# Column attention with convolution branches: four row tiles for the scores, the last keys turned on the tensor engine, stores on the sync engine

## The chip, the cores and the metric

The kernel runs on one core of a Trainium2 chip, in one launch. The metric is the device time in microseconds (us), lower is better. Three timed runs of the kernel before gave 4137.09, 4142.52 and 4157.9 us; the median is 4142.52.

The engines are TensorE (PE; its weight loads have a row of their own, PEld), VectorE (DVE), ScalarE (ACT), GpSimd (POOL) and SyncE (SP, which only issues transfers here). Each engine works through its own list of instructions, and semaphores tie the lists together. A transfer is issued by SP or ACT and then carried by 16 DMA engines.

## The reference

All data is 32-bit float. The input x has 8 images of 256 channels, 160 rows (H) and 160 columns (W). IC is 32.

```python
q = prelu(bn(conv1x1(x, q_w)))           # 32 channels, and k and val in the same way
qr = q.transpose(0, 3, 2, 1).reshape(B * W, H, IC)
kr = k.transpose(0, 3, 1, 2).reshape(B * W, IC, H)
att = softmax(qr @ kr)                    # per image column: 160 queries x 160 keys
for w, d in ((d1_w, 1), (d2_w, 3), (d3_w, 5)):
    t = relu(bn(conv3x3(val, w, dilation=d)))
    branches.append(att @ t.transpose(0, 3, 1, 2).reshape(B * W, H, IC))
res = concatenate(branches, axis=0).reshape(B, W, H, 3 * IC).transpose(0, 3, 2, 1)
out = prelu(bn(conv1x1(res, o_w)) + x)    # 96 -> 256 channels
```

The concatenation runs over the batch axis before the reshape, so an output image needs attended results of other images. That is why the output projection of an image trails the attention by three images.

## The kernel before, in words

The work goes image by image. An image has two stages.

**Rows stage.** x comes in 16 blocks of two rows from each fifth of the height (`load_rows`, two transfers a block). PE computes q, k and v of a block (`qkv`, L451 and L455), ACT makes the leaky part (L837), DVE joins them (L676, L685). Then PE runs twelve convolution pieces (`conv`, L484), ACT and DVE each keep half of every piece. The 160 columns of an image lie as four groups of 40 on the partitions: partition 32g+c is channel c of column group g.

**Columns stage.** 40 steps u; a step handles the four columns u, 40+u, 80+u and 120+u together. In PE's list of step u stand:
- `scores` of step u+1 (L514): five matmuls of the full array. The moving operand is k_img (128 partitions: four groups of 32 channels), 160 keys wide. The weights are `qdiag`, a block-diagonal spread of q made by POOL (L392), so that each matmul gives 32 queries of each of the four columns. The five results lie in two banks, `lo[:,0]` and `lo[:,1]`.
- `attend` of step u-1 (L539, L543): 40 products of column tiles (128 x 32). The first twenty use the last 32 keys (`pcol` times `t_apart`), the other twenty the first 128 keys (`probT` times `t_main`). They add into `pv_ps`.
- `turn_prob` of step u (L522, L527): transposes of the first 128 keys of the five parts. The last 32 keys are transposed by DVE (`turn_rest`, L729).

DVE takes row maxima (`row_max`, L721), ACT the exponentials (L889), ACT and DVE copy the transposes out of the accumulation banks (L869, L733), DVE divides by the row sums (`normalise`, L738, L742). ACT then issues three stores of the step (`store_attended`, L878) into the internal tensor `attended`. The buffer `obuf` has two turns.

From image 3 on each step also projects one piece of four rows of an earlier image: SP loads `zt` from `attended` and `xbuf` from x (L307, L310), PE transposes zt (`turn_z`, L555), ACT keeps it as `zc` (L896), PE projects in three parts, one bank each (L564), DVE adds xbuf (`residual`, L754), ACT takes the negative part (`negative_part`, L902), DVE finishes (`prelu_out`, L760), ACT issues the store (`store_out`, L882). `zbuf` has two turns.

So there are three columns stages without projection (images 0 to 2, called plain here) and five with it. A last part projects the three images that are left (L611 to L618, L799, L805, L938, L945).

While the last steps of a columns stage run, SP already loads four blocks of the next image (`early_rows`), which wait for `pv_done` since they lie over `t_main`. In the list of SP they stand between the loads for the projection:

```python
for v in range(NCH):
    load_for_proj(k, v, v % 2)
    if prefetch and v >= NCH - EARLY_X - 1 and v < NCH - 1:
        early_rows(b + 1, b, v - (NCH - EARLY_X - 1) + 1)
```

The order on every engine is written out by hand, there is no scheduler.

## Time and profile before

The profiled execution took 4131.93 us, with a span of 4129.9 us on the core.

| Engine | busy us | share of the span |
|---|---|---|
| PE | 3714.8 | 90% |
| PEld | 2835.7 | 69% |
| DVE | 2267.1 | 55% |
| ACT | 1704.7 | 41% |
| POOL | 776.1 | 19% |

HBM traffic is 499.65 MB read and 288.36 MB written. The granted clock of PE is full speed in most of the 40 slices of the span and falls to 0.7 to 0.9 in the last part.

A busy PE is one with a matmul under way; since matmuls are pipelined, the busy share doesn't tell how near the engine is to its peak. The start times of successive groups tell more. In the timeline a row gives the start, the time covered, the engine, line and operands of a merged group, and in square brackets the idle time of the engine before it and what ended it.

### The profile page before, as it was taken

What the parts mean: (1) busy time and instruction counts of PE and PEld (TensorE: products, weight loads), DVE (VectorE), ACT (ScalarE), POOL (GpSimd) and SP (SyncE); (2) the same over time, 40 slices, a digit from 0 to 9 for tenths busy, and PEclk for the clock granted to TensorE, in tenths of its full rate; (3) what the DMA queues carried; (4) which work ended last, traced back from release to release, by engine and by line L of the source; (5) the groups of instructions that cost most, each with busy time, mean ns of one, the idle gap of its engine ahead of it and who ended that gap; (6) DMA issues with size and microseconds to landing.
All of it is one profiled execution on the core that took longest, in us unless ns stands there. A gap on an engine that the chain in (4) does not pass through costs nothing.

```text
span 4129.9 us, 168538 instructions
## 1 busy us (share of the span) xinstructions
PE 3714.8 (90%) x70112; PEld 2835.7 (69%) x70112; DVE 2267.1 (55%) x4084; ACT 1704.7 (41%) x3365; POOL 776.1 (19%) x669
## 2 busy tenths in 40 slices
PE   7998999899899998999989998999989999878887
PEld 3686578468747885578855887568875688655555
DVE  5154335425443775347752576526764277587878
ACT  3253335325333553235532454424543255344444
POOL 0062035005301331023300233003320033100000
PEclk9999999999999999999999999999999999897878
DMA  8124323611533777447773578616785177799999
GB/s 271 39 60 153 130 59 109 209 40 51 162 130 115 255 254 236 137 144 256 261 247 101 169 255 287 236 39 222 252 275 198 52 251 255 232 374 324 375 318 357
DMA packets 571360, 814.45 MB, mean 197 GB/s; under 512 B 67872, under 2 KB 406784, under 8 KB 570624
## 3 DMA queue, kind: packets, MB, share of 16 engines
q1 hardware_dynamic: 356864, 515.44, 38.5%
q10 hardware_dynamic: 213760, 288.39, 20.1%
q8 instruction: 560, 9.18, 0.9%
q14 instruction: 176, 1.44, 0.1%
HBM read 499.65 MB, written 288.36 MB: 191 GB/s over the span
## 4 chain that ended last, share of the span: by engine, by line
PE 45%; DMA 18%; ACTq 11%; DVE 11%; ACT 7%; issue 7%; POOL 0%; SPq 0%; DVEq 0%; POOLq 0%
DMA attended<-obuf 11%; PE lo L484 10%; PE hi L484 10%; ACTq L878 9%; PE hi L451 7%; DVE zbuf L760 6%; PE hi L455 4%; PE lo L514 4%; DMA out<-t_main 4%; PE hi L618 4%; ACT rbuf L902 3%; DMA xa<-x 3%; PE hi L539 3%; ACT zc L896 2%; PE hi L543 2%
## 5 line engine op out<-in xcount | busy, mean ns | idle before, releaser
L564 PE MATMUL hi<-zc,wout 97*128 97x256 f32 (+1 forms) x2400 | 501.3, 360 | 87.5 <-ACT zc L896 85.9
L889 ACT ACTIVATE prob<-lo,nmax 128x160 f32<-128x160 f32 x1600 | 488.0, 400 | 175.1 <-DVE nmax L721 174.8
L869 ACT ACTIVATE probT<-lo 128x512 f32<-128x512 f32 x320 | 191.2, 597 | 856.1 <-PE lo L527 528.2
L564 PEld LDWEIGHTS hi<-zc,wout 97*128 97x128 f32 x2400 | 420.5, 195 | 175.3 <-ACT zc L896 130.6
L514 PE MATMUL lo<-k_img,qdiag 128*128 128x160 f32 x3200 | 508.1, 307 | 29.0 <-POOL qdiag L392 25.0
L392 POOL TENSOR_TENSOR qdiag<-q_img,signed_quarter 128x640 f32<-128x640 f32 x320 | 511.7, 1600 | 8.0 <-PE lo L514 7.9
L402 POOL TENSOR_TENSOR t_apart<-t_rest,quarter 128x388 f32<-128x388 f32 x320 | 267.5, 836 | 1198.3 <-PE hi L543 1198.3
L514 PEld LDWEIGHTS lo<-k_img,qdiag 128*128 128x128 f32 x3200 | 454.3, 194 | 37.7 <-issue 31.6
L484 PE MATMUL hi<-v_img,wconv 32*32 32x320 f32 (+7 forms) x13824 | 413.7, 503 | 27.3 <-issue 26.9
L618 PE MATMUL hi<-k_img,wout 96*128 96x320 f32 x960 | 352.7, 520 | 94.3 <-ACT k_img L938 83.3
L742 DVE TENSOR_TENSOR obuf<-hi,rden 128x480 f32<-128x480 f32 x320 | 210.5, 658 | 410.7 <-DMA attended<-obuf 398.8
L484 PE MATMUL lo<-v_img,wconv 32*32 32x480 f32 (+5 forms) x13824 | 412.2, 505 | 25.2 <-issue 24.2
L837 ACT ACTIVATE leak<-hi,leakbias,alphas 128x400 f32<-128x400 f32 (+1 forms) x384 | 272.2, 712 | 350.6 <-DVE k_img L676 130.3
L539 PE MATMUL hi<-t_apart,pcol 128*32 128x97 f32 x12800 | 342.3, 254 | 62.0 <-DVE probT L733 44.9
L721 DVE TENSOR_REDUCE nmax<-lo 128x3 f32<-128x480 f32 (+1 forms) x640 | 337.0, 567 | 85.6 <-PE lo L514 85.4
L484 PEld LDWEIGHTS hi<-v_img,wconv 32*32 32x32 f32 x13824 | 283.7, 103 | 141.7 <-issue 84.8
L484 PEld LDWEIGHTS lo<-v_img,wconv 32*32 32x32 f32 x13824 | 279.1, 103 | 147.3 <-issue 92.2
L451 PE MATMUL hi<-xa,wqkv 128*32 128x400 f32 x3072 | 307.8, 519 | 55.0 <-issue 22.2
L760 DVE SCALAR_TENSOR_TENSOR zbuf<-rbuf,unleak,zbuf 128x1280 f32<-128x1280 f32 x200 | 309.9, 1550 | 81.8 <-ACT rbuf L902 80.6
L539 PEld LDWEIGHTS hi<-t_apart,pcol 128*32 128x32 f32 x12800 | 272.6, 112 | 109.2 <-issue 83.4
L618 PEld LDWEIGHTS hi<-k_img,wout 96*128 96x128 f32 x960 | 204.0, 223 | 193.9 <-DVE t_main L799 94.0
L543 PE MATMUL hi<-t_main,probT 128*32 128x97 f32 x12800 | 334.2, 250 | 0.0
(75 smaller groups left out, 4256.0 us busy)
## 6 DMA issues: line engine op xcount, KB each, us to landing
xa<-x SPq DMA_DIRECT2D x192, 800.0 KB, 7.6
xbuf<-x SPq DMA_DIRECT2D x200, 640.0 KB, 6.4
out<-zbuf ACTq DMA_DIRECT2D x200, 640.0 KB, 4.9
attended<-obuf ACTq DMA_DIRECT2D x960, 80.0 KB
t_main<-x SPq DMA_DIRECT2D x120, 640.0 KB, 9.7
out<-t_main ACTq DMA_DIRECT2D x120, 640.0 KB, 7.7
t_main<-x SPq DMA_DIRECT2D x64, 800.0 KB, 11.3
zt<-attended SPq DMA_DIRECT2D x200, 240.0 KB, 6.1
```

The source lines that it names most:

```text
L392: pool.tensor_tensor(qdiag[:, m].rearrange("c q (g p) -> c q g p", g=G), q_img[:, u, :].rearrange("c (p q) -> c q p", q=NQ).unsqueeze(2).t ...
L451: mm = pe.matmul(bank[IC * g:IC * g + IC, 0:PXQ], wqkv[:, t, n, :], rows[:, :, :, WG * g:WG * g + WG].rearrange("p n r w -> p r n w"), sta ...
L484: mm = pe.matmul(banks[IC * o:IC * o + IC, g, 0:rows * cols].rearrange("p (r w) -> p r w", r=rows)[:, r0:r1, c0:c1], wconv[IC * g:IC * g + ...
L514: mm = pe.matmul(s_ps[n][:, H * a:H * a + H], qdiag[:, m, q, :], k_img[:, u, :], start=True, stop=True)
L539: pe.matmul(pv_ps[IC * g:IC * g + IC, NV * q:NV * q + NV], pcol[:, m, q, :], t_apart[:, m, g, :], start=(q == 0), stop=False)
L543: mm = pe.matmul(pv_ps[IC * g:IC * g + IC, NV * q:NV * q + NV], probT[:, m, q, IC * g:IC * g + IC], t_main[:, WG * g + u, :], start=False, ...
L564: mm = pe.matmul(pr_parts[n][:, f, :], wout[:, 128 * f:128 * f + 128], zc[:, m, y:z], start=True, stop=True)
L618: pe.matmul(tail_pr[2 * n + f][:, 0:2 * W], wout[0:NB, 128 * f:128 * f + 128], ring_zc[:, m % 2, 2 * W * n:2 * W * n + 2 * W], start=True, ...
L721: dve.tensor_reduce(nmax[:, m, a:z], s_ps[n][:, 0:H * (z - a)].rearrange("p (q j) -> p q j", j=H), AX_X, ALU.max, negate=True).then_inc(ma ...
L760: dve.scalar_tensor_tensor(out=z, in0=rbuf[:, :], scalar=unleak[:, 3:4], in1=z, op0=ALU.mult, op1=ALU.add).then_inc(z_done, 1)
L878: act.dma_start(rows, obuf[:, m, r]).then_inc(att_out[m], 16)
L889: act.activation(prob[:, m, q].rearrange("p (n c) -> p n c", n=NQ), s_ps[n][:, H * a:H * a + H].rearrange("p (c n) -> p n c", n=NQ), ACT.E ...
```

## The change

- Scores: queries 0 to 127 of each column come from four matmuls, one for each column group, with 32 partitions of q and k each (row tiles) and a bank of its own for each (`rows_ps`). The last 32 queries of the four columns still use a block-diagonal matmul. POOL now stages `qs` and a smaller single `qdiag`.
- A part of the scores is now 128 queries of one column (four parts), and a fifth part of 32 queries of each column. Row maxima are three instructions on DVE in place of two.
- Last 32 keys: eight matmuls with column tiles against the identity, behind the transposes, in place of the DVE transpose. ACT keeps the result and the fifth transpose with one copy of 288 columns (`ptail`); DVE's copy of the fifth transpose goes.
- Stores of `attended` and `out` are issued by SP; `obuf` and `zbuf` have three turns.
- Projection: three parts in two banks; the first two ahead of `attend`, the third behind `turn_z` of the next step. `turn_z` writes `lo` banks 1 and 2 beside the scores and stands behind `attend`, ahead of `scores` at the start of the stage.
- Stage ends: the first q of a rows stage uses `lo[:,0]`; PE's wait for `o_kept` stands at the fifth product; ACT and DVE wait later. POOL stages the first q of a columns stage without waiting for the last convolution.

Core of the diff (PE, SP and POOL, then the order on DVE and ACT):

```diff
+                for v in range(2):
+                    load_z(k, v, v)
+                    load_x(k, v, v)
+                load_z(k, 2, 0)
+                for u in range(WG):
+                    if u + 3 < NCH:
+                        load_z(k, u + 3, (u + 3) % 2)
+                    if u > 0:
+                        store_out(k, u - 1)
+                        store_attended(b, u - 1)
+                    if u + 2 < NCH:
+                        load_x(k, u + 2, u % 2)
+                    if prefetch and u >= WG - EARLY_X - 2 and u < WG - 2:
+                        early_rows(b + 1, b, u - (WG - EARLY_X - 2) + 1)
...
-                for s in range(1, EARLY_X + 1):
-                    early_rows(b + 1, b, s)
+                for u in range(WG):
+                    store_attended(b, u)
+                    if u >= WG - EARLY_X - 1 and u < WG - 1:
+                        early_rows(b + 1, b, u - (WG - EARLY_X - 1) + 1)
...
+            def scores(b, u, k=None):
                 U = b * NCH + u
+                pe.wait_ge(exp_done, U * NQ + NQ)
+                if k is not None:
+                    pe.wait_ge(zc_kept, (k * NCH + max(u, 1)) * 2 + 2)
+                pe.wait_ge(q_staged, U * 2 + 2)
+                pe.sem_inc(waited, 1)
+                pe.matmul(s_ps[FIRST], qdiag[:, :], k_img[:, u, :], start=True, stop=True)
+                for g in range(G):
+                    mm = pe.matmul(s_ps[g], qs[IC * g:IC * g + IC].rearrange("c q p -> c (q p)"),
+                                   k_img[IC * g:IC * g + IC, u, :], start=True, stop=True)
+                mm.then_inc(s_done, 1)
...
+                pe.transpose(ptail_ps[:, 0:128], prob[:, m, FIRST, 0:128], ident[:, :])
+                for g in range(G):
+                    pe.matmul(ptail_ps[IC * g:IC * g + IC, 128:256], prob[:, m, g, 128:H], ident[:, :], start=True, stop=True)
+                for g in range(G):
+                    mm = pe.matmul(ptail_ps[IC * g:IC * g + IC, 256:PTAIL], prob[:, m, FIRST, 128:H],
+                                   ident[:, IC * g:IC * g + IC], start=True, stop=True)
+                mm.then_inc(pt_done, 1)
...
+                if k is not None:
+                    turn_z(b, 0, k, 0)
+                scores(b, 0, k)
...
                     if u + 1 < WG:
-                        scores(b, u + 1, 1 - m)
-                    if k is not None:
-                        if u == 0:
-                            pe.wait_ge(z_ones, k + 1)
-                        for n in range(len(PR_PARTS)):
-                            project(k * NCH + u, n, m)
+                        scores(b, u + 1, k)
+                    if k is not None and u > 0:
+                        project(U, V, 0, m)
+                        project(U, V, 1, m)
...
                     if u > 0:
                         attend(b, u - 1, 1 - m)
-                    turn_prob(b * NCH + u, m)
+                    if k is not None:
+                        if u + 1 < WG:
+                            turn_z(b, u + 1, k, 1 - m)
+                        project(U, V, 2, m)
+                    turn_prob(U, m, V)
...
-                    if u > 0:
-                        keep_last_tile(U - 1, 1 - m)
                     if u + 1 < WG:
                         row_max(U + 1, 1 - m)
                     if k is not None:
+                        residual(k * NCH + u, k, u, 0)
+                        residual(k * NCH + u, k, u, 1)
                         if u > 0:
-                            prelu_out(k * NCH + (u - 1), 1 - m)
-                        for n in range(len(PR_PARTS)):
-                            residual(k * NCH + u, k, u // 2, n, m)
-                    turn_rest(U, m)
+                            prelu_out(k * NCH + (u - 1), u - 1)
                     if u > 0:
-                        normalise(b, U - 1, (u - 1) // 2, 1 - m)
+                        normalise(b, U - 1, u - 1, 1 - m)
+                    if k is not None:
+                        residual(k * NCH + u, k, u, 2)
...
                         keep_first_tiles(U - 1, 1 - m)
-                    if k is not None:
-                        keep_zc(k * NCH + u, m)
-                        if u > 0:
-                            negative_part(k * NCH + (u - 1), 1 - m)
+                        keep_last_tiles(U - 1, 1 - m)
+                        if k is not None:
+                            negative_part(k * NCH + (u - 1), u - 1)
                     if u + 1 < WG:
                         exponentials(U + 1, 1 - m)
-                    if k is not None and u > 0:
-                        store_out(k, u - 1, 1 - m)
-                    if u > 1:
-                        store_attended(b, u - 2, m)
+                        if k is not None:
+                            keep_zc(k * NCH + u + 1, 1 - m)
```

A projection step in PE's list before, from the scores to the transposes (L514 scores, L564 projection, L539 and L543 attend, L522 and L527 transposes of the probabilities; ISA and REGISTER_ALU rows are waits and address work):

```order
L514 MATMUL lo<-k_img,qdiag 128x160 x3
L512 REGISTER_ALU
L514 MATMUL lo<-k_img,qdiag 128x160 x2
L561 ISA
L564 MATMUL hi<-zc,wout 128x256 x4
L564 MATMUL hi<-zc,wout 128x128 x2
L539 MATMUL hi<-t_apart,pcol 32x97 x20
L543 MATMUL hi<-t_main,probT 32x97 x20
L519 REGISTER_ALU
L522 MATMUL lo<-ident,prob 128x128 x4
L525 REGISTER_ALU
L527 MATMUL lo<-ident,prob 128x128
```

and the same place in PE's list now, from the scores up to the third part of the projection (L560 and L562 scores, L626 projection, L595 and L600 attend, L612 turn_z):

```order
L560 MATMUL lo<-k_img,qdiag 128x160
L562 MATMUL lo<-k_img,qs 128x160 x4
L620 ISA
L623 REGISTER_ALU
L626 MATMUL hi<-zc,wout 128x256 x4
L595 MATMUL hi<-t_apart,ptail 32x97 x20
L600 MATMUL hi<-t_main,probT 32x97 x16
L600 MATMUL hi<-t_main,ptail 32x97 x4
L607 ISA
L612 MATMUL lo<-ident,zt 96x80 x8
L620 REGISTER_ALU
L626 MATMUL hi<-zc,wout 128x128 x2
```

The number of score matmuls is the same, four of the five are row tiles; turn_z and the third part of the projection moved behind attend.

At the start of a projection columns stage PE's list before reads, from its last convolution products on (L484 convolution, L555 turn_z):

```order
L484 MATMUL hi<-v_img,wconv 32x12x35
L569 ISA
L512 ISA
L514 MATMUL lo<-k_img,qdiag 128x160 x3
L512 REGISTER_ALU
L514 MATMUL lo<-k_img,qdiag 128x160 x2
L548 ISA
L550 ISA
L555 MATMUL hi<-ident,zt 96x80 x8
```

and now (L531 convolution, L612 turn_z):

```order
L531 MATMUL hi<-v_img,wconv 32x12x35
L631 ISA
L605 ISA
L607 ISA
L612 MATMUL lo<-ident,zt 96x80 x8
L557 ISA
L558 ISA
L560 MATMUL lo<-k_img,qdiag 128x160
L562 MATMUL lo<-k_img,qs 128x160 x4
```

The transposes of zt, which wait for a load, moved ahead of the first scores.

SP's list of one projection step before:

```order
L307 ISA
L307 DMA zt<-attended 80x2x384
L309 ISA
L310 ISA
L310 DMA xbuf<-x 128x2x640
```

and now (L315 load_z, L339 store_out, L335 store_attended, L321 load_x):

```order
L315 ISA
L315 DMA zt<-attended 80x2x384
L339 DMA out<-zbuf 128x2x640
L329 REGISTER_ALU
L335 ISA
L335 DMA attended<-obuf 4x32x160
L335 ISA
L335 DMA attended<-obuf 4x32x160
L335 ISA
L335 DMA attended<-obuf 4x32x160
L320 ISA
L321 DMA xbuf<-x 128x2x640
```

The four stores of a step moved from ACT's list in between the two loads.

## Rows read from the trace of the kernel before

**Rows 1.** Waits of PE over the whole span: us, times, longest.
```profile
PE hi L564 <- ACT zc L896: 85.9, 165, 4.6
...
PE lo L514 <- POOL qdiag L392: 25.0, 8, 3.7
```
**Rows 2.** Windows: us, busy us (instructions) of PE, PEld, DVE, ACT, POOL, PEclk, DMA share, GB/s.
```profile
210.00:340.00 130.00, 128.92 (x3145) 118.03 (x3144) 78.25 (x202) 71.98 (x204) 79.35 (x67) 1.00 0.22 63
342.00:389.00 47.00, 26.45 (x586) 23.52 (x578) 12.26 (x33) 10.25 (x28) 8.82 (x8) 0.88 0.74 245
...
2330.00:2550.00 220.00, 211.43 (x3550) 189.65 (x3540) 159.57 (x308) 115.97 (x274) 74.21 (x62) 1.00 0.77 254
```
**Rows 3.** Timeline of one plain step: start, us, engine, line, operands, [idle before].
```profile
303.87 0.42 PEld L522 LDWEIGHTS lo<-ident,prob 128*128 128x128 f32 x4
303.87 0.66 PE L522 MATMUL lo<-ident,prob 128*128 128x128 f32 x4
...
304.26 0.14 PEld L527 LDWEIGHTS lo<-ident,prob 128*128 128x128 f32 x1
...
304.47 1.52 PE L514 MATMUL lo<-k_img,qdiag 128*128 128x160 f32 x10
...
304.90 0.60 ACT L869 ACTIVATE probT<-lo 128x512 f32<-128x512 f32 x1 [1.04 <-PE lo L527]
...
305.93 1.04 PE L539 MATMUL hi<-t_apart,pcol 128*32 128x97 f32 x40
...
306.79 1.02 PE L543 MATMUL hi<-t_main,probT 128*32 128x97 f32 x40
...
307.73 0.66 PE L522 MATMUL lo<-ident,prob 128*128 128x128 f32 x4
```
**Rows 4.** Timeline of one projection step.
```profile
2402.54 2.34 ACTq L878 DMA_DIRECT2D attended<-obuf  x3
...
2403.30 0.66 PE L522 MATMUL lo<-ident,prob 128*128 128x128 f32 x4
...
2404.46 1.56 PE L514 MATMUL lo<-k_img,qdiag 128*128 128x160 f32 x10
...
2404.92 0.60 ACT L869 ACTIVATE probT<-lo 128x512 f32<-128x512 f32 x1 [3.29 <-PE lo L527]
...
2406.22 2.44 PE L564 MATMUL hi<-zc,wout 97*128 97x256 f32 x12 [0.20 <-ACT zc L896]
...
2410.39 0.66 PE L522 MATMUL lo<-ident,prob 128*128 128x128 f32 x4
```
**Rows 5.** Timeline of PE in a convolution piece with 32 x 32 tiles.
```profile
482.21 3.21 PE L484 MATMUL lo<-v_img,wconv 32*32 32x280 f32 x128 [0.26 <-issue]
```
**Rows 6.** Timeline at the end of a plain columns stage.
```profile
342.74 0.84 POOL L402 TENSOR_TENSOR t_apart<-t_rest,quarter 128x388 f32<-128x388 f32 x1 [1.47 <-PE hi L543]
...
361.83 0.66 DVE L742 TENSOR_TENSOR obuf<-hi,rden 128x480 f32<-128x480 f32 x1 [4.56 <-DMA attended<-obuf]
...
388.67 4.41 PE L451 MATMUL hi<-xa,wqkv 128*32 128x400 f32 x32 [3.46 <-issue]
```
**Rows 7.** Timeline at the end of a projection columns stage.
```profile
2553.92 0.84 POOL L402 TENSOR_TENSOR t_apart<-t_rest,quarter 128x388 f32<-128x388 f32 x1 [4.66 <-PE hi L543]
...
2611.43 4.23 PE L451 MATMUL hi<-xa,wqkv 128*32 128x400 f32 x24 [3.66 <-issue]
...
2617.34 7.01 SPq L265 DMA_DIRECT2D xa<-x  x6
```
**Rows 8.** Timeline at the start of that columns stage.
```profile
2300.95 0.35 SPq L307 DMA_DIRECT2D zt<-attended  x1
...
2303.64 3.03 PE L514 MATMUL lo<-k_img,qdiag 128*128 128x160 f32 x10 [3.56 <-POOL qdiag L392]
...
2318.07 0.83 POOL L402 TENSOR_TENSOR t_apart<-t_rest,quarter 128x388 f32<-128x388 f32 x1 [7.37 <-PE hi L543]
```
**Rows 9.** DMA issues in 2298 to 2325: times, KB, median us to landing.
```profile
zt<-attended SPq DMA_DIRECT2D x5, 240.0 KB, 4.0
```
**Rows 10.** DMA issues in 2330 to 2550, in the same columns.
```profile
xbuf<-x SPq DMA_DIRECT2D x31, 640.0 KB, 6.4
```

261 lines of the change are left out of this document (137 added, 124 removed).

## The prediction

> **What bounds the kernel now.** I read the windows by stage first, then the timeline of one step of each kind, the waits of PE, and last the two ends of a columns stage. In the windows [rows 2] the reader is to see that PE is busy nearly without a break in the middle of a columns stage: 128.92 of 130 us in the plain one, 211.43 of 220 us in one with projection. POOL runs two instructions a step, so these windows hold 67/2 = 33.5 and 62/2 = 31 steps: a plain step takes 3.88 us, a projection step 7.10 us. At the end of the plain stage the picture is another one: PE is busy 26.45 of 47 us, at a clock of 0.88 [rows 2]. So three things decide: PE's work in a step, the waits inside a projection step, and the two ends of each of the eight stages.
>
> The plain step [rows 3] is PE's work alone: transposes 303.87 to 304.47 = 0.60 us, ten score passes 304.47 to 305.93 = 1.46 us, attend 305.93 to 307.73 = 1.80 us, together 3.86.
>
> In the projection step [rows 4], 2403.30 to 2410.39 = 7.09 us, PE has one hole. The scores start at 2404.46 and, by the plain step, fill 1.46 us up to 2405.92; the projection starts only at 2406.22, when ACT has kept zc. That hole is 0.30 us, and PE's own work 6.79 us. ACT is late since it was issuing three stores until 2404.88 and began the copy of the transposes at 2404.92. Over all steps this wait is 85.9 us [rows 1], stage ends included.
>
> **PE's work in a step after the change.** Scores. A full-array pass of 160 columns takes (1.46 - 0.07)/10 = 0.139 us, with 0.07 for the change of mode worked out below [rows 3]. The fifth part keeps two passes: 0.28 us. The four row tiles are eight passes with a 128-column weight load each, which no row shows. If all four tiles stream at once it is two passes, 0.27 us; if each runs alone it is 8 x 0.139 = 1.11 us. The weight loads lie between: four transposes' loads go by in 304.26 - 303.87 = 0.39 us, 0.098 each at most [rows 3]. In the convolution, which does use row tiles, 128 load and pass pairs with 32 weight columns start within 3.21 us less one pass of some 0.4, 22 ns a pair [rows 5]; four times that for 128 columns is 0.088. I take eight loads one behind another at 0.088: 0.70 us.
>
> The Trainium skill, TensorE: Matmul & The Clock Gate, section LDWEIGHTS, puts a weight load at columns/1.2 ns whatever the number of rows. By it eight loads would take 0.86 us, 0.16 more a step and some 45 us more in all; it speaks against row tiles with 128 columns. The loads of rows 3 are a little quicker than that.
>
> Tail. The eight new column-tile matmuls are sixteen passes. For column tiles forty passes of 97 columns take 306.79 - 305.93 = 0.86 us [rows 3], 0.172 a set of four matmuls, so a set of 128 columns takes 0.172 x 128/97 = 0.23. The set of 32 columns is held by its eight starts of 0.0215, 0.17. Rounded down for what the rows leave open: 0.38 us.
>
> Mode changes. In the plain step the change from the full array to column tiles costs 305.93 - 304.47 - 1.39 = 0.07 us, and back (307.73 - 306.79 against 0.86 for the same work) 0.08 [rows 3]. A step now has four more changes (into and out of row tiles, into and out of the tail): 4 x 0.07 = 0.28 us.
>
> Sum a step: 0.28 + 0.70 + 0.38 + 0.28 = 1.64 where 1.46 was: +0.18 us. Its bounds are -0.25 (tiles all at once: 1.21) and +0.59 (each alone: 2.05).
>
> **Steady steps.** Plain: 3 stages x 35 steps x 0.18 = +19 us. If the tiles all overlapped, the plain step would still not fall below about 3.85: the copy of the first four transposes starts 0.65 us after the last of them starts, takes 0.60 [rows 3], the new 288-column copy adds some 0.4, then attend 1.80 and three transposes 0.4. So the lower bound here is 0.
> Projection: zc is now made a step ahead and ACT issues nothing, so the hole goes. What is late next? DVE is busy 159.57/31 = 5.1 us of a step and ACT 115.97/31 = 3.7 [rows 2]; the change gives DVE one reduction for a transpose and a copy, and ACT a copy of some 0.4. By my laying out of a step the third residual has over 1 us in hand before the next projection. I find no wait: 6.79 + 0.18 = 6.97 against 7.10, 5 x 35 x -0.13 = -23 us (bounds -0.56 and +0.28 a step).
> The cover here is the load of x. It stands behind three stores in SP's list, which take 2.34 us to issue [rows 4]; its buffer comes free about 6.6 us into a step, so it is issued at about 8.6, and the first residual wants it at 2.3 + 2 x 6.97 = 16.3. That leaves 7.7 us where 6.4 is the median landing [rows 10]. 1.3 us in hand, thin but positive.
>
> **End of a plain stage.** Between step 35 (342.74) and the first product of the next image (388.67) lie 45.9 us [rows 6]. Five free steps' worth of work would be far less. DVE waits 4.56 us for stores to land before it may overwrite obuf [rows 6], since four blocks of x are loading, and scores, attend and the rest queue behind DVE. Three turns give a store a step more, and the loads now start behind the store of step 35, some three steps later. Landing of 6 to 8 us then fits in three steps of 4. I get four steps 4 x 4.04 = 16, the last attends and their copies 8, the turn of the loop 3: 27 us. Gain 19 x 3 = 57 us. The blocks themselves: at the 245 GB/s of this window [rows 2] one of 1.6 MB takes 6.7 us, four 27 us. The next image starts some 16 us behind the first of them, has its own first block already, and uses one in 4.4 us (the 4.41 in rows 6), so it wants the fourth at 34: in time.
>
> **End of a projection stage** (four with loads for a next image). Step 35 to the first product: 2611.43 - 2553.92 = 57.5 us [rows 7]. Here the transfers themselves are near their limit, so only part goes: four steps 28, about 5 lost to late x, the rest 12.5: 45.5. Of the 12 gained about 3 are given back, as the next blocks are issued only when out is stored (2617.34, 6 us into the rows stage [rows 7]) and PE then catches up with them. -9 x 4 = -36 us.
>
> **Start of a projection stage.** PE's list now has turn_z ahead of the scores. The load of zt is issued at 2300.95 [rows 8] and takes 4.0 us [rows 9]; before, the scores ran meanwhile from 2303.64. Now: turn_z 2305.0, at the low clock 0.9; zc kept 2307.3; scores (cold, 2.2) 2309.5; maxima and exponentials 2312.1; scores of step 1 2313.3; exponentials and turn_z of step 1 2316.1; third part and transposes 2317.9; scores of step 2 2319.5; projection 2321.3; attend 2323. That point was 2318.07 [rows 8]. 5 x 4.9 = +24 us. Start of a plain stage: POOL's staging no longer holds the scores (25.0 us in eight waits [rows 1]), but DVE is still keeping the convolution; I take -1.4 x 3 = -4.
>
> **Sum.** +19 - 23 - 57 - 36 + 24 - 4 = -77 us against the profiled execution of 4131.93: 4055. The median of the timed runs lies 10.6 above that execution, so I predict 4065 us.
>
> **Rivals.**
> A. The row tiles overlap fully. For it: the convolution's tiles give 22 ns a pair, far under a pass of its own. Against it: 128 weight columns each. Projection step 6.54, -0.56 x 175 = -98; plain 0; the ends and starts -73: 3961, as a run 3970.
> B. Leaving a mode empties the array. Four transposes cover 0.66 us, with 0.12 between their starts [rows 3], so a pass is under way for 0.29 us and some 0.18 of that is pipeline. If each of the four added changes costs 0.18 and not 0.07, a step gains 0.18 + 0.44 = 0.62 of work: 175 x 0.31 = +54, 105 x 0.62 = +65, less 73: 4178, as a run 4188. It turns the sign from +0.45 a step on. Against it are the two changes of 0.07 and 0.08 in rows 3.
> The Trainium skill, TensorEngine Tiling (Array Packing), section Key Properties, says that changing the tiling mode drains the TensorE; in full that would be this rival.
> C. The single list of SP makes x late in every step. Two steps must hold 6.5 us of work and issue and the landing: at a landing of 8.5 us instead of 6.4 a step takes 7.5. +0.40 in place of -0.13 a step is +93: 4148, as a run 4158. For it: stores and loads share one queue. Against it: the DMA share is 0.77 [rows 2].
> D. The ends don't improve: the stores now queue behind the blocks in the same list, and DVE waits as before. Then -57 and -36 fall out: 4148, as a run 4158.
>
> **How the numbers follow.** A difference under 0.5% (21 us) can't be told from no change. Chances: forecast 0.45, A 0.20, B 0.12, C 0.12, D 0.11. The forecast's own range is 4020 to 4110. From A's time to just above C and D, 3965 to 4165, leaves out B and some of A. Faster: the forecast, A, and about a third of C and D, 0.73. Same: another third, 0.09. Slower: B and the rest, 0.18.
>
> **What would show it.** Plain steps near 4.04 and projection steps near 6.97, by POOL's instructions in the same windows. The row tiles' loads spaced by 0.09. No wait of PE for zc; PE's waits at the stage ends for obuf gone, 27 and 45 us from step 35 to the next image. A wait of several us for zt at the start of a projection stage. ACT without issues. Wrong it would be if a projection step were bound by DVE waiting for xbuf, or if the score passes took over 1.6 us.

## The result and the profile after

The changed kernel takes 4125.74 us (median of 19 runs, 4108.34 to 4147.61), the kernel before 4141.78 (19 runs): a ratio of 0.9958, interval 0.9944 to 0.9973. The gain is 0.4%, clear of the noise of 19 runs but small, where 1.9% was forecast. The profiled execution of after took 4126.98 us, its span 4125.2. The profiled execution of before, 4131.93, was quicker than all of its 19 timed runs (4133.24 at the least), so sums against it show a gain too small by some 10 us.

Where it came from is best read by stage. The table sums stretches of both traces, in us (the number of stretches in brackets). "Start" runs from the last convolution product to POOL's `t_apart` of step 2, "steps" from there to step 35, "end" from step 35 to the next image's first product; the tail begins at the first product with `wout`.

| stretch (number) | before | after | difference | forecast |
|---|---|---|---|---|
| rows stages (8) | 604.2 | 619.8 | +15.6 | none |
| convolutions (8) | 851.5 | 847.4 | -4.1 | none |
| plain starts, steps, ends (3) | 37.1, 383.5, 136.7 | 39.4, 386.5, 94.2 | +2.3, +3.0, -42.5 | -4, +19, -57 |
| projection starts, steps (5) | 89.8, 1184.6 | 125.0, 1157.7 | +35.2, -26.9 | +24, -23 |
| projection ends (4), last end | 232.7, 53.4 | 234.6, 50.6 | +1.9, -2.8 | -36, 0 |
| tail | 534.9 | 548.6 | +13.7 | none |

Timeline of a plain step of after (start, us, engine, line, operands, [idle before]); it answers [rows 3].

```profile
303.10 0.66 PE L571 MATMUL hi<-ident,prob 128*128 128x128 f32 x4
...
303.80 0.42 PE L579 MATMUL hi<-ident,prob 128*32 128x128 f32 x8
...
304.21 0.54 PE L560 MATMUL lo<-k_img,qdiag 128*128 128x160 f32 x2
...
304.68 0.31 PEld L562 LDWEIGHTS lo<-k_img,qs 32*128 32x128 f32 x8 [0.17 <-issue]
304.68 0.55 PE L562 MATMUL lo<-k_img,qs 32*128 32x160 f32 x8
305.17 0.82 PEld L595 LDWEIGHTS hi<-t_apart,ptail 128*32 128x32 f32 x40 [0.17 <-issue]
...
306.97 0.55 PE L571 MATMUL hi<-ident,prob 128*128 128x128 f32 x3
```

The step is 3.87 us, where it was 3.86. The eight row-tile passes take 0.49 us up to the start of the next group, a change of tiling among it; their loads take 0.31 in all. At the changes of tiling (from the full array to tiles, from row tiles to column tiles, and back) the weight loader stands still for 0.17.

Windows of after, in the columns of [rows 2], the first and last in the same stretches; the third is a projection start.

```profile
210.00:340.00 130.00, 128.56 (x3583) 105.03 (x3583) 64.20 (x163) 82.45 (x231) 57.25 (x99) 0.98 0.21 63
342.00:389.00 47.00, 37.56 (x849) 27.03 (x853) 14.35 (x35) 19.50 (x47) 8.61 (x14) 0.89 0.60 188
...
2272.00:2312.00 40.00, 32.85 (x459) 25.28 (x436) 14.64 (x25) 14.78 (x33) 6.00 (x12) 0.70 0.34 105
2330.00:2550.00 220.00, 212.60 (x4063) 174.77 (x4062) 158.48 (x279) 135.90 (x310) 72.23 (x93) 1.00 0.78 258
```

Waits of after over the span (us, times, longest):

```profile
DVE zbuf L818 <- DMA xbuf<-x: 202.7, 114, 7.5
DVE zbuf_high L818 <- DMA xbuf<-x: 101.0, 54, 8.7
...
DVE v_img L761 <- DMA attended<-obuf: 27.1, 6, 11.7
...
PE lo L612 <- DMA zt<-attended: 20.1, 5, 4.3
```

The load of x in 2330 to 2550, in the columns of [rows 10]:

```profile
xbuf<-x SPq DMA_DIRECT2D x31, 640.0 KB, 7.4
```

PE's wait for zc of [rows 1] is gone from the steps. In its place DVE waits for x, 168 times in the 200 steps. Projection steps are 6.82 where nothing is late, and about every third is 7.34 to 7.44, the landing of x (7.4, against 6.4 in [rows 10]). The mean over steps 2 to 35 is 1157.7/165 = 7.02, before 1184.6/165 = 7.18.

Timeline of the end of a projection stage of after, SP's issues and DVE's waits (it answers [rows 7]):

```profile
2548.59 6.30 SPq L335 DMA_DIRECT2D attended<-obuf  x3
...
2555.18 0.70 SPq L321 DMA_DIRECT2D xbuf<-x  x1
2556.08 2.56 SPq L273 DMA_DIRECT2D t_main<-x  x2
...
2561.47 6.14 SPq L335 DMA_DIRECT2D attended<-obuf  x3
...
2562.60 1.29 DVE L818 TENSOR_TENSOR zbuf<-hi,xbuf 128x512 f32<-128x512 f32 x2 [4.42 <-DMA xbuf<-x]
...
2567.90 1.62 SPq L321 DMA_DIRECT2D xbuf<-x  x1
...
2576.25 1.29 DVE L818 TENSOR_TENSOR zbuf_high<-hi,xbuf 128x512 f32<-128x512 f32 x2 [8.66 <-DMA xbuf<-x]
```

Three store issues that take 2.0 to 2.4 us elsewhere take 6 us behind an early load (`t_main<-x` here), the load of x stands behind them in SP's order, and DVE waits 4.4 and 8.7 us for it. In the four projection ends together DVE had waited 85.3 us for stores of `attended` before (20 waits); now it waits 87.6 us for x (19 waits) and no longer for stores.

Timeline of the start of that stage, answering [rows 8]:

```profile
2277.95 0.36 SPq L315 DMA_DIRECT2D zt<-attended  x1
...
2281.26 1.30 PE L612 MATMUL lo<-ident,zt 80*96 80x80 f32 x8 [4.26 <-DMA zt<-attended]
...
2301.57 1.84 PE L595 MATMUL hi<-t_apart,ptail 128*32 128x97 f32 x40
```

PE waits 4.26 us for zt and then works on at the lower of its two clock levels, 1.2 GHz, up to 2305: the granted clock of the window from 2272 to 2312 is 0.70, and the attend products, 1.04 us for a group of 40 in [rows 3], take 1.84. At the start of the same stage of the kernel before, the granted clock was 0.91; in after it was 0.50 for 24 us (columns of [rows 2]):

```profile
2300.00:2318.00 18.00, 14.24 (x159) 13.02 (x157) 10.60 (x17) 9.69 (x22) 9.27 (x8) 0.91 0.61 183
```
```profile
2281.10:2305.00 23.90, 20.85 (x168) 15.96 (x168) 7.81 (x15) 8.49 (x22) 4.24 (x8) 0.50 0.33 102
```

### The profile page after: what moved, and what is told of

The parts are those of the page before. It is cut to its first block, busy times and chain, and to the rows that moved or that the text cites. A ratio compares the mean times of both kernels' runs of the same rounds, so it can differ in the third digit from the quotient of the medians.

```text
span 4125.2 us, 178042 instructions
## 1 busy us (share of the span) xinstructions
PE 3758.4 (91%) x75232; PEld 2699.2 (65%) x75232; DVE 2188.4 (53%) x3765; ACT 1864.3 (45%) x3685; POOL 682.6 (17%) x989
## 4 chain that ended last, share of the span: by engine, by line
PE 51%; DMA 22%; SPq 9%; DVE 9%; issue 7%; ACT 1%; ACTq 1%; DVEq 0%
DMA xbuf<-x 14%; PE lo L531 10%; PE hi L531 10%; SPq L335 6%; PE hi L498 6%; PE hi L689 5%; PE hi L502 4%; PE hi L595 3%; DMA xa<-x 3%; PE hi L600 3%; DMA out<-t_main 3%; PE hi L626 2%; DVE zbuf L824 2%; PE lo L562 2%; PE hi L571 2%
## 5 line engine op out<-in xcount | busy, mean ns | idle before, releaser
L626 PE MATMUL hi<-zc,wout 97*128 97x256 f32 (+1 forms) x2400 | 557.5, 371 | 62.1 <-DVE zbuf L818 36.3
L626 PEld LDWEIGHTS hi<-zc,wout 97*128 97x128 f32 x2400 | 410.5, 198 | 140.0 <-issue 73.5
L794 DVE TENSOR_REDUCE nmax<-lo 128x2 f32<-128x320 f32 x640 | 283.7, 485 | 307.9 <-PE lo L562 307.9
L531 PE MATMUL lo<-v_img,wconv 32*32 32x320 f32 (+6 forms) x13824 | 414.4, 501 | 24.8 <-issue 24.6
L531 PE MATMUL hi<-v_img,wconv 32*32 32x320 f32 (+8 forms) x13824 | 416.6, 503 | 20.5 <-issue 19.9
L531 PEld LDWEIGHTS lo<-v_img,wconv 32*32 32x32 f32 x13824 | 274.9, 103 | 153.1 <-issue 98.1
L531 PEld LDWEIGHTS hi<-v_img,wconv 32*32 32x32 f32 x13824 | 278.7, 103 | 140.9 <-issue 89.0
L595 PE MATMUL hi<-t_apart,ptail 128*32 128x97 f32 x12800 | 343.9, 254 | 18.9 <-issue 12.1
L818 DVE TENSOR_TENSOR zbuf<-hi,xbuf 128x512 f32<-128x512 f32 (+1 forms) x405 | 230.5, 595 | 225.7 <-DMA xbuf<-x 202.7
L595 PEld LDWEIGHTS hi<-t_apart,ptail 128*32 128x32 f32 x12800 | 272.8, 112 | 108.0 <-issue 106.0
L948 ACT ACTIVATE zc<-lo 96x320 f32<-96x320 f32 x400 | 152.2, 429 | 384.5 <-PE lo L612 384.0
L861 DVE SCALAR_TENSOR_TENSOR t_main<-hi,colbias,t_main 128x320 f32<-128x320 f32 x480 | 242.0, 546 | 117.9 <-PE hi L689 107.6
L498 PE MATMUL hi<-xa,wqkv 128*32 128x400 f32 x2944 | 290.7, 511 | 11.8 <-DMA xa<-x 11.7
L931 ACT ACTIVATE probT<-hi 128x512 f32<-128x512 f32 x320 | 191.3, 598 | 214.2 <-PE hi L571 214.2
L600 PE MATMUL hi<-t_main,probT 128*32 128x97 f32 x10240 | 278.4, 250 | 0.0
L993 ACT ACTIVATE t_main<-t_main 128x1280 f32<-128x1280 f32 x120 | 152.5, 1271 | 218.4 <-DVE t_main L861 122.6
```

The lines of the kernel that those rows point to most:

```text
L498: mm = pe.matmul(bank[IC * g:IC * g + IC, 0:PXQ], wqkv[:, t, n, :], rows[:, :, :, WG * g:WG * g + WG].rearrange("p n r w -> p r n w"), sta ...
L531: mm = pe.matmul(banks[IC * o:IC * o + IC, g, 0:rows * cols].rearrange("p (r w) -> p r w", r=rows)[:, r0:r1, c0:c1], wconv[IC * g:IC * g + ...
L595: pe.matmul(pv_ps[IC * g:IC * g + IC, NV * q:NV * q + NV], ptail[:, m, at:at + IC], t_apart[:, m, g, :], start=(q == 0), stop=False)
L600: mm = pe.matmul(pv_ps[IC * g:IC * g + IC, NV * q:NV * q + NV], turned, t_main[:, WG * g + u, :], start=False, stop=(q == NQ - 1))
L626: mm = pe.matmul(pr_parts[n][:, f, :], wout[:, 128 * f:128 * f + 128], zc[:, m, y:z], start=True, stop=True)
L794: dve.tensor_reduce(nmax[:, m, a:a + 2], rows_ps[:, a:a + 2, :], AX_X, ALU.max, negate=True).then_inc(max_done, 1)
```

## Experiments

Stage sums are those of the table; each run's ratio is to the kernel before on the same chip. Where no interval stands, there was one run.

### Do the small sums return?

e5_before2 and e6_after2 are the two kernels unchanged.

> The kernel before, unchanged, profiled a second time. In the first profile its last stage (from the first product with wout to the end of the span) took 534.9 us, the rows stages together 604.2, the projection starts 89.8. Theory: these are properties of the kernel; each returns within 1% (tail 530 to 540), and the 13.7 us that the changed kernel's tail is longer are an effect of the change. Rival: the tail follows the granted clock, which differs between executions (0.85 in before's tail, 0.83 in after's); then this tail comes out anywhere from 530 to 560 and the 13.7 us are no effect of the change.

> The changed kernel, unchanged, profiled a second time. First profile: tail 548.6 us, rows stages 619.8, projection starts 125.0, projection ends 234.6, plain ends 94.2. Theory: starts, ends and rows return within some 5 us each, since they hang on the order of the transfers. Rival: the rows stages and starts also scatter with the clock, by 10 us or more, and then the small sums (rows +15.6, tail +13.7) can't be charged to the change.

Before took 4139.58 us and gave rows stages 606.0, projection starts 89.9, ends 231.6, tail 534.0: all as in the first profile. After took 4155.63 us and gave 630.2, 123.4, 237.1 and 547.8 (plain ends 86.5, plain starts 40.2). Projection starts, projection ends and the tail return within some 3 us, as both theories had it. The rows stages of after are 15.6 and 26.0 above the first profile of before, so real, but their size scatters. The plain ends scatter by 8 and the convolutions by more: 851.5 and 856.9 for before, 847.4 and 868.0 for after. So the -4.1 of the table can't be told from scatter. In this pair of single runs the changed kernel is the slower one; that it gains 0.4% rests on the 19 runs of each.

The rows stages grow only behind plain stages: 79.4, 77.0 and 84.0 us in after, for 74.8, 75.3 and 75.1. There DVE's first copy of `v_img` waits for attended stores (5.5, 4.4 and 11.7 us), which it never did in before; behind projection stages the wait is 2.2 us at the most. So 15 of the 42.5 us that the plain ends gain are given back at once.

The tail's code is the same in all kernels. Its window is longer where its granted clock is lower. The rows are the whole tails of after, of e11_spall and of e13_late (columns of [rows 2]):

```profile
3576.60:4125.20 548.60, 446.84 (x1912) 304.08 (x1912) 418.22 (x600) 236.05 (x359) 0.00 (x0) 0.81 0.97 339
```
```profile
3541.60:4074.50 532.90, 418.39 (x1912) 286.10 (x1912) 415.61 (x600) 234.79 (x359) 0.00 (x0) 0.87 0.99 349
```
```profile
3516.00:4063.50 547.50, 448.45 (x1912) 305.11 (x1912) 418.42 (x600) 236.63 (x359) 0.00 (x0) 0.81 0.98 339
```

e11_spall and e13_late differ in the order of a few loads of earlier stages alone, and yet by 14.6 us in the tail. So the +13.7 need not be a price of the new code in the steps: an order of loads moves the tail as much. They do return with the kernel (534.0 and 547.8), so they belong to its result, and e5_before2's rival, a scatter from one execution to the next, is out; but no part of the change is shown to be their cause. What sets the tail's clock stays open.

### What the row tiles cost

e7_rows2 issues the four row-tile products twice.

```
-                for g in range(G):
+                for g in (*range(G), *range(G)):
                     mm = pe.matmul(s_ps[g], qs[IC * g:IC * g + IC]...
```

> The changed kernel with the scores' four row-tile products issued twice (the second set writes the same results again), 320 steps. The question is what four products on row tiles cost: the changed kernel's trace shows the eight passes in 0.49 us with their weight loads spaced by about 0.03. Theory (tiles side by side): the second set adds 0.2 to 0.5 us a step, the plain step goes from 3.87 to 4.1 to 4.35. Rival (the prediction's own term: loads one behind another, 0.088 each, 0.70 a set): +0.7, the plain step 4.55 or more. The whole kernel: 4125 + 320 x the addition where TensorE bounds, so 4190 to 4285 by the theory, 4350 by the rival, less where projection steps wait for x anyway.

Measured: plain step 4.14 (3.87 before the doubling), projection step 7.09 where nothing is late (6.82). The second set adds 0.27 in both, which is the 0.27 that the prediction worked out for tiles that all stream at once (two passes of 0.139 [rows 3]), and not 0.70. The rival is out. The whole took 4179.2 us, 24 more than e6_after2 on the same chip and under the 4190 that the theory gave at the least: by the stage sums the plain steps grew by 29 us, the projection steps, which wait for x, by 20, and other stretches scattered.

The Trainium skill, TensorE: Matmul & The Clock Gate, section LDWEIGHTS, gives a load columns/1.2 ns. By an estimate from that page the eight loads of a second set, one behind another, take 0.85 us and would have made the step 3.87 + 0.85 = 4.72; the trace has 4.14. The Trainium skill, TensorEngine Tiling (Array Packing), section Key Properties, says that different tiles load and multiply in parallel; the trace agrees, 4.14.

### What a change of tiling costs, and what binds then

e8_near moves the last keys' column tiles directly behind attend, also on column tiles, which saves two changes a step:

```
+                    turn_last_keys(U, m, V)      # behind attend(b, u - 1, 1 - m)
...
-                    turn_prob(U, m, V)
+                    turn_prob(U, m)              # the full-array transposes alone
```

> The changed kernel with the last keys' four column-tile products put directly behind the attend products of the step before (both on column tiles), so that TensorE changes its tiling twice a step less; the last tiles are copied by VectorE instead of ScalarE, and the attend's first half no longer waits for the copy of the turned scores. Theory (a plain step is bound by TensorE, and each change of tiling costs 0.1 to 0.17 us): plain steps 3.6 to 3.7 instead of 3.87, projection steps 6.7 instead of 6.99, 60 to 90 us off the whole: about 4050. Rival (the projection step is bound by the arrival of x and by VectorE): plain steps gain, projection steps stay, 4100 to 4115. Second rival (the added copy lengthens VectorE's chain): no gain or up to 1% slower.

4155.51 us, ratio 1.0011 (0.9986 to 1.0036): the theory's 60 to 90 us did not come. The step that nothing holds falls to 3.53 and 6.49, so two changes are worth 0.34, 0.17 each: PE does the same products in such a step, and 0.17 is also what its weight loader stands still for. (The same edit moves the copy of the last tiles from ScalarE to DVE.) But the means don't follow: plain 379.3/99 = 3.83 (3.90 in after), projection 1188.7/165 = 7.20 (7.02). In e8_near's timeline a plain step runs into this:

```profile
708.03 0.34 PE L601 MATMUL hi<-t_main,ptail 128*32 128x97 f32 x7
709.96 0.27 PE L601 MATMUL hi<-t_main,ptail 128*32 128x97 f32 x1 [1.58 <-issue]
```

PE stands in the middle of a run of like products and waits for nothing that the profile shows; such steps take 4.1 to 5.8 us, one 7.3. In the projection steps PE waits for DVE, which waits for x, and steps of 7.34 and 7.43 are frequent. Whether DVE's added copy has a part in that, as the second rival has it, no run isolates. e12_nearx adds the load of x ahead of the attended stores.

> e8_near (last keys' products beside attend) with x loaded ahead of the attended stores on SP, as in e1_xfirst. e8_near's own steps are 3.53 and 6.49 where nothing holds TensorE, but its means are 3.83 and 7.20: plain steps of 5.1 to 5.4 in which TensorE waits for nothing that the profile shows, and projection steps of 7.43 that wait for x. Theory A (the arrival of x is what binds the projection steps): steps near 6.5 to 6.6, projection steps' sum 1189 to about 1100, ratio 0.975 to 0.985. Theory B (TensorE is short of instructions and can't run the stage faster for long): the waits for x go and waits for its own instructions come in their place, the sum stays at 1150 or more, ratio 0.990 or above.

4124.86, ratio 0.9929 (0.9897 to 0.9962), projection steps 1147.8: theory B. The first eight or nine steps of a stage run at 6.5, then some of 7.3 to 11 come among them, with and without a wait for x. A shorter step of PE is not a shorter stage here. That these pauses are a shortage of instructions is a guess that no run isolates.

### SP's order at the stage's start and end in the changed kernel

e1_xfirst swaps two calls; e3_zt lets the first zt and x load while the convolutions still run.

```
                         store_out(k, u - 1)
-                        store_attended(b, u - 1)
                     if u + 2 < NCH:
                         load_x(k, u + 2, u % 2)
+                    if u > 0:
+                        store_attended(b, u - 1)
```
```
             def columns_stage_loads(b, k, prefetch=True):
-                sp.wait_ge(conv_done, (b + 1) * NCONV)     # e3_zt; zt's place in memory moved
```

> The changed kernel with one swap in SP's list: the load of x for a later piece is issued ahead of the three stores of attended, not behind them. Theory: the long projection steps (7.34 and 7.44 us among 6.82) come from x landing late because its issue stands behind 2.2 us of store issues, and at the stage ends behind 6 us of them. Then every projection step is 6.82 us, steps 2 to 35 take 225 us where they take 231.5, and the ends lose 5 to 10 us each: some 4070 us. Rival: the transfers themselves are too slow (the DMA engines are busy 77% there), so x lands as late as before and the time stays within 10 us of the changed kernel's.

> The changed kernel with the first zt and x of a columns stage loaded while the convolutions still run (zt lies elsewhere in the SBUF, SP does not wait for the last convolution). Theory: the start of a projection stage (last convolution to step 2) takes 22.6 to 28.2 us because PE waits 4.3 us for zt and then runs at the low clock for some 20 us; with zt there it takes 14 to 16: -9 x 5 = -45 us, 4080. Rival: the start is set by the chain from scores to exponentials to the next scores, and only the 4.3 us go: -20 us.

e1: 4129.49, ratio 0.9924 (0.9892 to 0.9955), an interval that overlaps after's. Its projection ends are 217.3, 4.3 less each and short of the theory's 5 to 10, and its steps 1152.9 for 1157.7. x lands in 6.5 us (7.4 in after, both in the middle of image 5), and most of DVE's waits for it are gone: 84 of 304 us are left, 62 of them in the four ends. In the projection steps PE waits for DVE no more, where it waited 28 us in after; 24 pauses of PE without a releaser, 15 us idle in sum, stand in their place. So x does come sooner, which the rival denied, and the time stays all the same.

e3: 4131.58, ratio 0.994 (0.9914 to 0.9966). The starts fall from 125.0 to 103.4, 4.3 each, which is just the wait for zt, as the rival had it. They are still 2.7 a stage longer than in before, and PE is at the lower clock for 10 to 14 us of each, for 3.4 in before. The convolutions are 880.8, against 847.4 and 868.0 in the two profiles of after; how much of that the edit costs can't be told from their scatter, and the ratio shows no gain over after.

### Which engine issues the stores

e2_act gives both stores of the changed kernel back to ScalarE.

```
-                        store_out(k, u - 1)        # SP
-                        store_attended(b, u - 1)   # SP
+                        store_out(k, u - 2)        # ScalarE, behind the exponentials
+                        store_attended(b, u - 2)
```

> The changed kernel with both kinds of stores issued by ACT again, between the exponentials and the copy of zc, two steps behind; three turns of obuf and zbuf kept. Theory that one list of issues is the limit: SP has only loads, the projection steps fall to 6.82 us as far as ACT's 2.8 us of issues fit, and the projection stage ends fall from 58.6 us to under 52, since x is issued as soon as its buffer is free: some 4080 us. Rival, transfers limit the ends: the ends stay at 57 to 59 us. Rival, ACT's issues are worse than SP's: the hole before the projection comes back and a step takes 7.1.

4201.2, ratio 1.011 (1.007 to 1.0149). Plain steps alternate between 3.9 and 4.7 (428.3 for 386.5), and plain ends are 133.0 again. Beside the two copies of turned scores that ScalarE now makes, issues of 0.6 to 1.3 us lengthen every second step. The theory missed the projection ends too: SP's list holds only loads there, and still they are 235.2, where 4 x 52 was the most it allowed. DVE no longer waits for x but 33 us for stores of `out`, and ScalarE stands in its own issues (15 us before the copy of zc in the end of image 4). The ends stay as the rival that blamed the transfers had it; e14_afterlate below shows that an order of the loads can shorten them all the same.

The next three start from the kernel before: e4_obuf3 gives obuf a third turn and nothing else, e9_spaced adds the spacing of the early loads at plain ends, e10_spplain lets SP issue the plain stages' stores between them.

```
+MO = 3
-            obuf = sb("obuf", [128, 2, ND, NQ * IC], columns_stage)
+            obuf = sb("obuf", [128, MO, ND, NQ * IC], columns_stage)
...
                 for s in range(1, EARLY_X + 1):
-                    early_rows(b + 1, b, s)
+                    sp.wait_ge(pv_done, b * NCH + (XT_COLS + 4 + s))   # e9_spaced
+                    load_rows(b + 1, s)
```
```
+                for u in range(WG):                                    # e10_spplain, SP
+                    store_attended(b, u)
+                    if u >= WG - EARLY_X - 1 and u < WG - 1:
+                        early_rows(b + 1, b, u - (WG - EARLY_X - 1) + 1)
```

> The kernel before with three turns of obuf and nothing else of the change. Theory: the plain stage ends lose what they lose in the changed kernel by the third turn alone, 45.9 to some 33 us, 3 x 13, and the projection ends a few us each: 4095 to 4105 us, faster than the changed kernel. Rival: the gain at the plain ends comes from the later start of the loads, which the single list of SP brings, and three turns alone give less than half of it (over 4125 us).

> The kernel before with three turns of obuf (as e4_obuf3) and, in the three plain stages, the four early loads of the next image's rows let go one step apart, as the changed kernel does, instead of all at the same step; the attended stores stay on ScalarE. Question: did the plain ends fall from 136.7 to 94.2 because the early loads are spread, or because SP issues the stores? Theory (ScalarE is the place: its store issues take 4 to 5 us beside the loads in e4_obuf3's trace, and the copy of the turned scores waits behind them): spreading helps little, plain ends 120 to 131, the whole within 0.3% of e4_obuf3 (0.993 to 0.996 of before). Rival (the four loads at once are the cause): plain ends near 94, ratio 0.985 to 0.988.

> The kernel before with three turns of obuf and, in the three plain stages alone, the attended stores issued by SP between the early loads, as the changed kernel has them; scores, last keys, projection and all stores of the projection stages as before. Theory: plain ends 136.7 to about 94, plain steps 383.5 and everything else as before; the whole 4090 to 4105, ratio 0.987 to 0.991, so that this part alone is worth more than the whole change. Rival (the plain ends gain comes from the shorter chain of the row tiles too): plain ends 110 to 125, ratio 0.992 to 0.995.

| | ratio (interval) | plain ends |
|---|---|---|
| e4_obuf3 | 0.9957 (0.9937 to 0.9977) | 130.8 |
| e9_spaced | 1.0001 (0.9983 to 1.0019) | 109.3 |
| e10_spplain | 0.9926 (0.9905 to 0.9946) | 82.6 |

The plain end of e4_obuf3 shows why a third turn alone gives little there: DVE's waits shrink from 4.56 [rows 6] to 0.7 us and less, but ScalarE now sits in its own issues, and the copy of the turned scores behind them:

```profile
367.17 4.90 ACTq L881 DMA_DIRECT2D attended<-obuf  x2
367.63 0.66 DVE L745 TENSOR_TENSOR obuf<-hi,rden 128x480 f32<-128x480 f32 x1 [0.73 <-DMA attended<-obuf]
372.12 0.60 ACT L872 ACTIVATE probT<-lo 128x512 f32<-128x512 f32 x1 [7.39 <-issue]
```

So the plain ends' gain has three parts: the turn 6, the spacing 21, SP as issuer 27 us; the theory of e9 had put the second at 0 to 10, its rival at all of it. In e9 and e10 the rows stages behind plain stages grew by 11 to 14 us each (rows stages together 643.8 and 640.7), and e10's profiled tail was 556.8; that hides most of it, and both ratios are worse than their theories'. e10's lies where its rival put it, though its plain ends are shorter than either had them. e4's ratio, the same as the whole change's, is not explained by its stage sums, which differ from before's by 0.6 us in the span. That comparison is weak: it sets one execution against the quick first profile of before, on another chip, and on e4's own chip the median of before was 4155.69. The ratio rests on timed runs alone.

e11_spall takes the attended stores off ScalarE in the projection stages too.

```
                     load_for_proj(k, v, v % 2)
+                    if v > 2:
+                        store_attended(b, v - 3)      # SP
```

> As e10_spplain, and in the projection stages too SP issues the attended stores, each behind the load of x of three steps later; the stores of the output stay on ScalarE. Theory (a single queue for loads and stores makes x late at the stage ends): projection ends stay at 225 to 237 although ScalarE is free of six issues a stage end, projection steps 7.10 stay, ratio as e10_spplain within 0.2%. Rival (ScalarE's issues bound the projection ends as they do the plain ones): projection ends 232 to 190 or less, ratio 0.978 to 0.983.

4073.83, ratio 0.9806 (0.9776 to 0.9837). Theory and rival both missed; the ratio lies in the rival's range for another reason. The ends grew from 235.2 (e10_spplain) to 258.1, but the step that nothing holds fell to 6.63 and the sum of the steps from 1185.3 to 1113.7, 7.18 to 6.75 in the mean. Timeline of a projection step in e11_spall, to be laid beside [rows 4]:

```profile
1410.55 0.60 ACT L887 ACTIVATE probT<-lo 128x512 f32<-128x512 f32 x1 [2.82 <-PE lo L539]
...
1411.02 1.56 PE L531 MATMUL lo<-k_img,qdiag 128*128 128x160 f32 x10
1411.05 0.75 ACT L905 ACTIVATE zc<-hi 96x320 f32<-96x320 f32 x2
...
1411.73 3.06 SPq L326 DMA_DIRECT2D attended<-obuf  x3
...
1412.42 2.34 PE L581 MATMUL hi<-zc,wout 97*128 97x256 f32 x12
```

ScalarE is at the copy as soon as the first four transposes are done, instead of 2.3 us of issues later. PE waits for nothing, and its own step is 6.63, less than the 6.79 that the prediction read into [rows 4] and less than the 6.82 of the changed kernel. From the scores' start to the projection it is 1.40 us here and 1.76 in [rows 4], so that hole was 0.36 and not 0.30; the projection behind it takes 2.26 to the next group, 2.37 behind the hole.

The Trainium skill, DMA: Bandwidth & Descriptors, section Issuing engines are not separate DMA queues, says that starting transfers from several engines saves only the sequencer's time to start them, usually small beside the transfer. Here that time was 2.34 us a step on ScalarE [rows 4], and moving it to SP took 0.43 off the mean step.

### What sets the length of a projection end

e13_late is e11_spall with the four early loads behind the last load of x; e14_afterlate is the changed kernel with the same edit.

```
-                    if prefetch and v >= NCH - EARLY_X - 1 and v < NCH - 1:
-                        early_rows(b + 1, b, v - (NCH - EARLY_X - 1) + 1)
+                    if prefetch and v == NCH - 1:
+                        for s in range(1, EARLY_X + 1):
+                            early_rows(b + 1, b, s)
```

> e11_spall with the four early loads of the next image's rows, in the projection stages, all issued by SP behind the last load of x instead of between the loads of zt and x of the last four steps. In e11_spall the last steps take 15.4, 8.1 and 15.6 us instead of 6.63 while TensorE waits for zt, and SP's issues of attended stores take 1.3 to 1.8 us each there. Theory (the order in SP's queue): the last steps return to 6.7, projection ends 258 to 170 to 200, the rows stages wait for their blocks a little (up to +5 each); the whole 4000 to 4030, ratio 0.963 to 0.971. Rival (the transfers in all are what takes the time, in any order): the ends shrink by what the rows stages grow, ratio as e11_spall, 0.978 to 0.984.

> The changed kernel with the same single edit: the four early loads of a projection stage issued behind the last load of x. Theory: projection ends 234.6 (58.9, 57.9, 59.2, 58.6) to about 180 to 195, so the term that the prediction put at -36 would show here; ratio to before 0.983 to 0.987. Rival: ends as they are, or rows stages longer by the same, ratio 0.994 to 0.997.

e13: 4056.91, ratio 0.978 (0.9756 to 0.9804); ends 258.1 to 175.3, all last steps at 6.7, but rows stages 635.5 to 696.6. e14: 4121.71, ratio 0.994 (0.9915 to 0.9965); ends 234.6 to 184.6, rows stages 619.8 to 661.0. On the ends the theory held, on the whole time the rival: the order in SP's list sets the ends, and the rows stages give back 61 of 83 us in e13 and 41 of 50 in e14. In e13_late's timeline it is this:

```profile
1571.68 8.63 SPq L267 DMA_DIRECT2D t_main<-x  x3
...
1580.57 14.07 SPq L326 DMA_DIRECT2D attended<-obuf  x9
...
1599.63 0.74 DVE L703 SCALAR_TENSOR_TENSOR v_img<-hi,colbias,leak 128x500 f32<-128x500 f32 x1 [14.56 <-DMA attended<-obuf]
...
1600.42 5.56 PE L469 MATMUL hi<-t_main,wqkv 128*32 128x400 f32 x32 [10.89 <-DVE v_img L703]
```

v_img lies where obuf lay, so its first copy waits for the last attended stores, and these stand behind four early loads. This wait is 14 to 15 us in each of the four rows stages behind projection stages, and none in e11_spall. e15_split puts them behind the second, e16_splitall does so at the plain ends as well.

```
-                        for s in range(1, EARLY_X + 1):
+                        for s in (1, 2):
                             early_rows(b + 1, b, s)
                 for u in range(NCH - 3, NCH):
                     store_attended(b, u)
+                if prefetch:
+                    for s in (3, 4):
+                        early_rows(b + 1, b, s)
```

> e13_late with the last three attended stores of a projection stage issued by SP between the second and the third early load instead of behind the fourth. In e13_late the rows stages after them are 89 to 91 us instead of 74 to 76 since the copy of v_img waits for those stores (95.3 us in 7 waits). Theory (the order): that wait shrinks to a few us, rows stages after projection 90 to about 78, ends stay near 44: another 40 to 50 us, ratio 0.966 to 0.971. Rival (the transfers in all): rows stages stay at 88 or the third and fourth block come late instead, ratio 0.976 to 0.981.

> e15_split with the same order at the plain ends: early loads 1 and 2 behind the stores of steps 35 and 36, loads 3 and 4 behind the store of the last step. Theory: the three rows stages after plain stages (86.2, 87.0 and 87.2 us in e13_late) fall to about 77, another 20 to 30 us: ratio 0.959 to 0.966. Rival: the blocks 3 and 4 come late and PE waits for xa or t_main loads instead, no gain over e15_split.

e15: 4011.99, ratio 0.9654 (0.9623 to 0.9685), rows stages 662.6 (78 to 83 each behind projection, the wait of v_img 6 to 8). e16: 3992.07, ratio 0.961 (0.9578 to 0.9643), rows stages 633.8, projection ends 174.8, plain ends 81.8. The three rows stages behind plain stages were 86 to 89 in e15 and are 75 to 77 in e16. Both theories held; e16_splitall is the fastest kernel of this study, 3.9% under before and 3.5% under after (0.961/0.9958).

e17_aftersplit gives the changed kernel this order.

> The changed kernel with e16_splitall's order of transfers: in the projection stages early loads 1 and 2 behind the last load of x, 3 and 4 behind the last attended store; in the plain stages 1 and 2 behind the stores of steps 35 and 36, 3 and 4 behind the last one. Theory (the rest of the change costs: projection starts 125 against 92, projection steps 1158 against 1119, convolutions a little less): projection ends near 185, rows stages near 630, 4125 less 50 less some 10 is about 4065, ratio 0.977 to 0.984, 1.5 to 2% above e16_splitall. Rival (the rest of the change is worth something once the order is right): ratio 0.961 or below.

4086.83, ratio 0.9814 (0.9771 to 0.9857): projection ends 178.4, rows stages 631.9. It lies 2.1% above e16_splitall. By their stage sums the rest of the change costs: projection steps 1160.2 against 1118.6, projection starts 123.2 against 92.1, plain starts, steps and ends together 524.5 against 500.2, tail 543.5 against 534.8; the convolutions are alike (859.9 and 858.9). The theory held.

## Why the prediction was wrong

Forecast were -77 us by the sum; the profiled execution gave -5, the medians -16. The direction was right and 4125.74 lies between 3965 and 4165, but above the 4020 to 4110 of the forecast itself, and most of the gain did not come.

- **Projection ends, -36 forecast, +1.9 measured.** This is the step that failed. "The transfers themselves are near their limit, so only part goes" took a relief for granted, since stores no longer blocked DVE, and put 5 us an end to late x. One wait took the other's place: 85.3 us of DVE for stores before, 87.6 for x after, over the four ends. The prediction named SP's list in rivals C and D and left it out of this term; rival D had the mechanism, with DVE waiting for x instead of obuf, here and not at the plain ends. Of what stands ahead of x, the early loads weigh most: behind the last load of x, they leave ends of 184.6 (e14_afterlate); the stores alone behind x, 217.3 (e1_xfirst); the stores on ScalarE, 235.2 (e2_act). The order alone is worth 50 to 83 us of the ends (e14_afterlate, e13_late), of which the next rows stages take back all but 9 and 22.
- **Rows stages, nothing forecast, +15.6 and +26.0.** The prediction asked whether blocks come in time and said yes, and PE's waits for them are short. What it did not ask is who waits for the last stores: the copy of v_img. Changing only where the stores stand among the early loads, e15_split and e16_splitall brought the rows stages from 696.6 to 662.6 and 633.8.
- **Plain ends, -57 forecast, -42.5 measured.** The ends are 32.6, 33.8 and 27.8 instead of 27. DVE's wait for stores goes, as forecast, but the third turn that was to free it gives 6 of 54 us by itself; the spacing and the issuer give the rest (e4_obuf3, e9_spaced, e10_spplain). The prediction didn't price the issuer. With the rows stages behind them, the ends gained 27 and not 42.5.
- **Projection starts, +24 forecast, +35.2 measured.** The wait for zt was right (4.3 us). A start grew by 7.0 and not 4.9; the lower clock lasted 10 to 24 us of it, where the prediction took it for turn_z and the first scores alone.
- **Plain steps, +19 forecast, +3.0 measured.** Two terms were wrong and nearly cancel. Tiles stream side by side, 0.27 and not 0.70 (rival A's premise, e7_rows2); a change of tiling costs 0.17 and not 0.07 (rival B's price, e8_near), 0.4 more for four. The last keys' tiles take 0.41 from start to start with a change among it, so 0.24 and not 0.38. That adds to 0.18 - 0.43 + 0.40 - 0.14 = 0.01 a step. The 0.07 for the change into column tiles was worked out in a circle, from the 0.139 that had been got by taking it off; e11_spall's scores with no change behind them (1.40) leave 0.06, so the old change was read about right and is no measure of the new ones.
- **Projection steps, -23 forecast, -26.9 measured.** The size is right by luck. PE's own step is 6.82 and not 6.97: it starts from 6.63 (e11_spall) and not from 6.79. And the cover of 1.3 us that was called thin is gone: x lands in 7.4 us and not 6.4, and two shorter steps take the other 0.3; 6.82 and the waits make 7.02. The prediction itself said that a step bound by DVE waiting for xbuf would make it wrong.
- **Tail, +13.7.** It goes with the granted clock and not with code of the tail. Nothing in the rows of before pointed to it.

One reading went wrong at the root. The hole of 0.30 us in [rows 4] was rightly laid to ScalarE's issues, but it was read too small and taken as all that they cost. Taken away alone, on the old order of PE, they were worth 0.43 a step in the mean (7.18 to 6.75, e11_spall), where the whole change gave 0.16.

What is left open: the pauses of PE without a releaser, the tail's clock, and why the timed runs of e4_obuf3 are 0.4% faster with stage sums that are the same.

## What to carry to other kernels

Where one engine issues loads and stores from one list, read the list as a program: each transfer put ahead of another delays it by its issue as well, and an issue of 0.8 us became 2 behind a large load. Move a whole bundle only after each part has been priced alone: here one part of it, the attended stores issued by SP from three turns of obuf, was worth 1.9% on its own and 3.9% with the order of the loads set right; the bundle was worth 0.4%, and 1.9% with the same order. When a wait goes, follow the buffer into the next stage, since the memory that a late store still holds may be the next stage's first output.
